# Second group's sorted transposes one unit later, third part's features one step later, its gathers added in pieces of two tiles

**Trace summary.** How to read it: one execution, slowest core, us unless ns; L and a number is a source line. 1 busy time by engine, 2 the same in 40 slices (tenths; PEclk the granted TensorE clock), 3 DMA queues, 4 the chain that set the end, 5 groups by cost and what they waited for, 6 DMA issues and landing times.

```text
span 179.7 us, 4968 instructions
## 1 busy us (share of the span) xinstructions
PE 160.4 (89%) x1615; PEld 145.0 (81%) x1615; DVE 137.3 (76%) x350; ACT 114.2 (64%) x281; POOL 84.9 (47%) x139
## 2 busy tenths in 40 slices
PE   0599799999999999989999999698999859999990
PEld 0369599999999999969989997586999658999980
DVE  0436999997368999989999999997689704675585
ACT  3336766646478759779795545849598614877530
POOL 6080000000399996797379968742117400771470
PEclk9999999999999999999999999999999978999996
DMA  4899396999500000000000001117001185134264
GB/s 123 281 341 312 92 299 186 320 308 347 154 11 10 18 15 18 13 6 18 18 0 11 14 11 44 35 44 220 3 0 47 46 246 168 43 103 121 58 181 131
DMA packets 26824, 19.83 MB, mean 110 GB/s; under 512 B 4712, under 2 KB 23536, under 8 KB 26800
## 3 DMA queue, kind: packets, MB, share of 16 engines
q1 hardware_dynamic: 25616, 17.38, 32.4%
q0 software_dynamic: 896, 1.84, 3.7%
q10 hardware_dynamic: 288, 0.30, 0.6%
HBM read 13.28 MB, written 5.64 MB: 105 GB/s over the span
## 4 chain that ended last, share of the span: by engine, by line
PE 33%; DVE 23%; issue 14%; POOL 10%; DMA 9%; SPq 4%; ACT 4%; POOLq 1%; DVEq 0%; ACTq 0%
PE ps_out L464 7%; DVE a L904 6%; POOL routed L1287 5%; POOL sorted_scratch L1278 4%; DMA region<-in_L_cond_skill_down 3%; DVE a_sb L898 3%; PE ps_up L450 3%; PE ps_up L451 3%; PE ps_up L452 3%; PE ps_gate L450 3%; PE ps_gate L452 3%; PE ps_gate L451 3%; DVE w L868 2%; DMA routed<-routed_scratch,slot_u 2%; SPq L347 2%
## 5 line engine op out<-in xcount | busy, mean ns | idle before, releaser
L720 ACT ACTIVATE g_sb<-ps_gate 128x512 f32<-128x512 f32 x48 | 28.4, 592 | 23.7 <-PE ps_gate L452 22.2
L898 DVE SCALAR_TENSOR_TENSOR a_sb<-g_sb,mix_w,ps_up 128x512 f32<-128x512 f32 x32 | 23.8, 745 | 6.1 <-PE ps_up L452 2.8
L450 PE MATMUL ps_gate<-x,w 128*128 128x256 f16 x96 | 26.7, 279 | 1.4 <-DVE x L874 1.4
L450 PE MATMUL ps_up<-x,w 128*128 128x256 f16 x96 | 26.6, 277 | 1.5 <-DVE a L898 1.4
L452 PE MATMUL ps_gate<-x,w 128*128 128x256 f16 x96 | 26.8, 279 | 0.0
L451 PE MATMUL ps_gate<-x,w 128*128 128x256 f16 x96 | 26.8, 279 | 0.0
L451 PE MATMUL ps_up<-x,w 128*128 128x256 f16 x96 | 26.5, 277 | 0.0
L452 PE MATMUL ps_up<-x,w 128*128 128x256 f16 x96 | 26.5, 276 | 0.0
L726 ACT ACTIVATE a<-a_sb 128x512 f16<-128x512 f32 x32 | 20.0, 624 | 6.8 <-DVE a_sb L898 6.7
L480 PE MATMUL ps_out<-w,a 128*128 x128 | 23.4, 219 | 1.0 <-issue 0.9
L868 DVE SCALAR_TENSOR_TENSOR w<-region,w 128x512 f16<-128x512 f32 x26 | 17.4, 681 | 7.8 <-ACT w L704 5.7
(11 more groups left out here) (148 smaller groups left out, 397.1 us busy)
## 6 DMA issues: line engine op xcount, KB each, us to landing
region<-in_L_cond_skill_gate SPq DMA_DIRECT2D x8, 256.0 KB, 4.2
region<-in_L_cond_skill_up SPq DMA_DIRECT2D x8, 256.0 KB, 4.4
region<-in_L_cond_skill_down SPq DMA_DIRECT2D x8, 256.0 KB, 5.1
x_tok<-in_x SPq DMA_DIRECT2D x4, 256.0 KB, 6.2
f_raw<-in_L_ffn_expert_w SPq DMA_DIRECT2D x1, 1024.0 KB, 10.9
routed_scratch<-w SPq DMA_DIRECT2D x4, 256.0 KB, 3.9
sorted_scratch<-zeros SPq DMA_DIRECT2D x1, 960.0 KB, 10.6
sorted_scratch<-zeros SPq DMA_DIRECT2D x1, 832.0 KB, 10.9
```

The source lines that it names most:

```text
L450: pe.matmul(dst, w16[:, w_cols(e, 0, col)], x16[:, 0, xs], start=True, stop=False)
L720: act.activation(g_sb[:, Q % 2, :], ps_gate[Q % 2][:, :], ACT.Gelu_apprx_tanh, scale=1.0 / WS).then_inc(gelu_done, 1)
L898: dve.scalar_tensor_tensor(out=dst, in0=g_sb[:, Q % 2, :], scalar=weight, in1=ps_up[Q % 2][:, :], op0=ALU.mult, op1=ALU.mult).then_inc(pro ...
```

**Old kernel.**

| quantity | before |
|---|---|
| median of 3 runs | 181.9 us (180.92 to 181.96) |
| the profiled execution | 181.49 us |
| span of its trace | 179.7 us |
| PE busy | 160.4 us (89%) |
| DVE busy | 137.3 us (76%) |
| ACT busy | 114.2 us (64%) |
| POOL busy | 84.9 us (47%) |

**Reference program.**

```python
# stage 1: per batch, the two experts with the largest conditioning logits
out = sum_e dense_w[b, e] * ((gelu(x @ gate[e]) * (x @ up[e])) @ down[e])
c = out + (gelu(x @ shared_gate) * (x @ shared_up)) @ shared_down
# stage 2: per token, one expert
h = layernorm(c) * gamma + beta
shared_out = silu(h @ ternary(sw1).T) @ ternary(sw2).T
probs = softmax(h @ router_w.T)
e = argmax(probs)
routed = silu(h @ ternary(ew1[e]).T) @ ternary(ew2[e]).T
x = x + shared_out + max(probs) * routed
```

**Patch.** Five edits. The features and logits of the third part (tiles 8 to 11) move from steps (3, 5) and (3, 6) to (3, 6) and (3, 7). `sorted_T(0)` and `first_layer(1)` trade places. `sorted_T(4)` moves from unit 6 to behind `first_layer(7)`, and `sorted_T(5)` to behind `second_layer(6)`. The gathers of tiles 8 to 11 count as two pieces of two tiles, and the three pieces of group 1 are added behind the last dense unit. The store of batches 4 and 5 moves behind that of the last batch.

```diff
--- before.py
+++ after.py
@@ -48,8 +48,8 @@
 
     STATISTICS_AT = [(1, 3), (2, 2), (3, 2), (3, 7)]
     NORM_AT = [(1, 6), (2, 4), (3, 4)]
-    FEATURES_AT = [(2, 0), (2, 5), (3, 5)]
-    LOGITS_AT = [(2, 1), (2, 6), (3, 6)]
+    FEATURES_AT = [(2, 0), (2, 5), (3, 6)]
+    LOGITS_AT = [(2, 1), (2, 6), (3, 7)]
 
 
 
@@ -62,7 +62,7 @@
     DN = TT - NJ
 
     RUNS = [[3, 3, 2], [3, 3]]
-    PIECES = [(0, 0, 2), (0, 2, 4), (0, 4, 6), (0, 6, 8), (1, 8, 12), (1, 12, 14)]
+    PIECES = [(0, 0, 2), (0, 2, 4), (0, 4, 6), (0, 6, 8), (1, 8, 10), (1, 10, 12), (1, 12, 14)]
     TILE_UNITS = [(0, 0, 4), (0, 4, 4), (0, 8, 4), (0, 12, 3), (1, 0, 4), (1, 4, 3), (1, 7, 3), (1, 10, 3)]
     assert all(sum(n for g, _, n in TILE_UNITS if g == h) == GT[h] for h in range(NG))
 
@@ -426,9 +426,9 @@
 
             store(0, 2, out_ready, 2)
             store(2, 2, out_ready, 4)
-            store(4, 2, out_ready, 5)
             store(B - 1, 1, y_taken, len(UNITS))
-            store(B - 2, 1, out_ready, 6)
+            store(4, 2, out_ready, 6)
+            store(B - 2, 1, out_ready, 7)
             sp.wait_ge(out_stored, 16 * 5)
 
 
@@ -663,8 +663,8 @@
             first_layer(0)
             down(NQ - 3, experts[NQ - 3])
             down(NQ - 2, experts[NQ - 2])
+            first_layer(1)
             sorted_T(0)
-            first_layer(1)
             down(NQ - 1, experts[NQ - 1])
             second_layer(0)
             experts_of(0)
@@ -681,9 +681,13 @@
                     to_features(4, slots_ready, 2)
                 if u == TU[3]:
                     logits(4)
-                if u + 2 in TU:
+                if u == TU[4] - 1:
+                    sorted_T(4)
+                elif u + 2 in TU[:4] + TU[6:]:
                     sorted_T(TU.index(u + 2))
                 second_layer(u - 1)
+                if u == TU[4] - 1:
+                    sorted_T(5)
                 if u == TU[3] + 2:
                     experts_of(1)
             second_layer(len(UNITS) - 1)
@@ -1196,8 +1200,8 @@
                 if kind == "dense" and at < 2:
                     finish(2 * at)
                     finish(2 * at + 1)
-                elif kind == "dense":
-                    finish(at + 2)
+            for k in range(4, len(PIECES)):
+                finish(k)
```

**Predicted.** The prediction took PE's program order as the bound, with ready work behind late transposes. It summed 3.9 + 0.8 - 0.6 = 4.1 us of gain, giving 177.8 us, within 176.2 to 179.6 us.

**Outcome.** Run time went down by 1.7%.

The changed kernel takes 179.96 us (median of 22 runs, 177.82 to 182.62) against 182.82 us for the kernel before (22 runs, 180.59 to 183.75, taken beside it). The ratio is 0.9831, with a 95% interval of 0.9796 to 0.9866: the kernel is 1.7% faster, about 3.1 us. The forecast was 177.8 us within 176.2 to 179.6 us, a gain of 4.1 us: the time lies 0.36 us above that range, and the gain is about 1 us short. Executions fall into a faster and a slower state (the slower at a lower mean granted clock): medians are over all runs, ratios and their intervals over the faster ones alone, and three profiled executions (of the features' move alone, of the read ahead of unit 8's transposes and of two stores ahead of the loads) fell in the slower one, so their timelines aren't compared.

A forecast was written before the change was run, and what follows sets the result against it.

The forecast's parts named there:

- Where the bound lies: At group 1's first sorted transposes, PE's program order holds ready work for 2.93 us; gains there reach the end through group 1's gathers.
- The filled wait: PE before unit 8: 2.2 us of filled wait, 1.1 us of slow matmuls, 0.6 us of order no longer waiting: 3.9 us.
- The features' move: Ahead of that place, moving the features removes a PE wait of 1.46 us; about 0.8 us in all is gained.
- The feared stall of DVE: The logits, a step later, hold DVE in its full stretch; part of the strongest way to a slower kernel, about 184 us.
- The read of the tile experts: Reading the tile experts, with less PE work to hide behind, was set against the gains at 0.6 us.
- own way to a slower kernel: Later logits hold DVE, loads crowd with stores and gathers, PE waits before unit 8: about 184 us; slower by over 1%: 0.02.
- The smaller pieces: At the end of the kernel, worth little: the last piece sets the end as before.

**Why the prediction was wrong.**

The main cause of the measured outcome, by the traces: the change filled most of a wait of PE for a load (2.93 us before, 0.98 us after) with work that had stood behind it (twelve of its matmuls took 2.77 us there, at a granted clock down to 0.50, and take 1.50 us now, at 1.00), and then gave back 1.63 us in a new gap, in which PE reads the experts of group 1's tiles into registers. With the read moved to a stretch of few transfers that gap vanished, and unit 8, the first unit of group 1's sorted tiles, began at 147.87 us instead of 149.73 us; it had begun at 152.27 us before the change. The timed runs don't show how the parts share the gain: with the transposes moved alone the kernel took 1.0035 of the time before (0.9984 to 1.0085).

- **Where the bound lies: right.** The prediction said that PE's program order holds ready work behind transposes whose load is late, and that filling the wait moves group 1's gathers and so the end. Unit 8 came 2.54 us earlier, the first of these gathers 2.40 us. Group 0's gathers, expected to move about as far, started only 1.26 us earlier (152.60 to 151.34 us), but the last of them began at 160.21 us, well clear of group 1's first at 165.53 us.
- **The filled wait: right, slightly oversized, one term without a row.** It expected 3.9 us without the read: 2.2 us of wait, 1.1 us of slow matmuls and 0.6 us of order that no longer waits for copies and splits. In the kernel with the read moved away, unit 8 began 4.40 us before its old time, of which 0.74 us came from upstream, so 3.66 us. The wait fell by 2.23 us there and the twelve matmuls by 1.2 us. No row before shows PE waiting for a copy or a split in that stretch; what stands in place of the 0.6 us is some 0.4 us from the first transposes and unit 7's first layer, which before ran at the lower clock too, less 0.2 us for the second transposes, now right ahead of unit 8. In the changed kernel 0.98 us of the wait remained, where 0.7 us was expected. The lower clock isn't in every execution of the kernel before: six of 19 had a mean granted clock of 0.999 or 1.0 and took 180.1 to 181.2 us, beside a median of 182.98 us, so what the clock gives back seems to belong to a part of them only.
- **The features' move: right.** Expected 0.8 us; unit 6 began at 141.12 us instead of 141.87 us, 0.75 us. The feared stall of DVE at the later logits didn't come. With this part alone the kernel took 0.9916 of the time before (0.9860 to 0.9973).
- **The read of the tile experts: the step that failed.** The prediction allowed 0.6 us for it, "which now has less PE work to hide behind". It measured 1.63 us. The allowance gives no source; whatever it went by, it left out that the read, 1.50 us before, also moved in time, into the stretch in which the stores of group 0's results fill the DMA engines (a DMA share, the mean busy share of the 16 DMA engines, of 1.05 against 0.56). There it took 2.86 us. With those stores held back and PE's program untouched it took 1.11 us and the gap was 0.35 us, which the allowance would have held. The missing 1.03 us is as large as what the gain falls short (3.1 us instead of 4.1 us). The prediction's own way to a slower kernel had PE idle again ahead of unit 8 among crowding transfers: idle it was, but for this read and not for a load.
- **The smaller pieces: about right.** They were called worth little, with the last piece setting the end as before. The last gather started 2.39 us earlier, and DVE's last addition ended 2.06 us earlier (177.52 to 175.46 us). Before, the chain of work that ended last left the gathers with the fourth of group 1's six and ran on through DVE's additions; after, it runs through the last gather, which landed at 174.82 us. The runs don't isolate this part.
- **The time.** The forecast of 177.8 us was 4.1 us below the 181.9 us median of three runs. Over 22 runs the kernel before took 182.82 us, so the base was 0.9 us low as well; the ratio, 0.9831 against a forecast of 0.9775, shows that the gain itself was too large by about 1 us. It took both to leave the range: 4.1 us off the true base is 178.7 us, and 3.1 us off the old one is 178.8 us, both inside it.

The sum with the measured read is 3.66 + 0.75 - 1.63 = 2.8 us at unit 8, near the 2.54 us that the traces show (the load came 0.28 us later than in the kernel with the read moved away) and the 3.1 us (2.4 to 3.7 us) of the timed runs.

**What to carry to other kernels.**

When work moves forward in one engine's program, list all that stands between it and the next dependent work, and that includes instructions which aren't counted as busy, such as a load of registers: what hid them may have moved away. Then ask what else happens on the chip at the new time, since an operation's duration from the old trace holds for the old traffic only. A read whose data has long been ready belongs in a quiet stretch well ahead of its first use.

**What the runs showed of the hardware.**

- A read of 13 values from an on-chip tile into PE's registers took 1.11 and 1.14 us in quiet stretches (DMA share 0.10 and 0.19), 1.50 us at 0.56, and 2.55 and 2.86 us among the stores of group 0's results (1.10 and 1.05): 85 to 220 ns a value. Group 0's read, of 15 values, took 1.60 us at 0.24. The share alone doesn't rank them all: one read of 13 took 1.69 us at 1.03, in the kernel with two stores ahead of the loads, and one 1.11 us at 0.47, where loads of sorted tiles were moving. Which of the transfers matters was not tried. The Trainium skill's "Runtime: NRT & Kernel Launch", section "Instruction fetch mechanics", gives about 200 ns a register for register loads from HBM, which aren't cached; the reads here are of on-chip memory and in quiet stretches less than half of that.
- The profile lays the gap behind such a read to "issue", or, in the kernel with the transposes moved alone, to a DVE operation that had ended 1.8 us before the read did. The view of the read's own source line shows it; the rows of busy time don't.
- Behind a PE wait of 2.93 us the granted clock was 0.50 from 147 to 149 us, and twelve matmuls took 2.77 us. In the changed kernel, where the wait was 0.98 us, it was 1.00 both ahead of that wait, where the same twelve took 1.50 us, and behind it.
